# Adapter weights from one table, slot tables on GpSimd, shares moved between VectorE, ScalarE and GpSimd, and a new order at the front of TensorE

**Profile.** One profiled execution on the slowest core, in us unless ns is written; L12 is line 12 of the kernel. 1 busy time (PEld: TensorE's weight loads), 2 busy tenths in 40 slices (PEclk: granted clock), 3 DMA queues, 4 the chain that ended last, 5 costly groups with the idle time before them and its releaser, 6 DMA issues.

```text
span 84.4 us, 1639 instructions
## 1 busy us (share of the span) xinstructions
PE 78.0 (92%) x458; PEld 65.3 (77%) x458; DVE 62.3 (74%) x176; ACT 50.5 (60%) x116; POOL 44.7 (53%) x88
## 2 busy tenths in 40 slices
PE   4999969999978999999999899999999999999950
PEld 1377747778847999888999688888999898999820
DVE  4368799999699365556399976369768998489970
ACT  6000585696995999696798273554726645376310
POOL 4892599998666198886677300000002895029700
PEclk9999999999999999999999999999999999999999
DMA  0565836999989880000000000000000000210004
GB/s 1 142 160 103 228 81 196 329 317 345 315 250 262 247 278 33 0 0 0 0 8 0 0 0 0 0 0 0 0 8 0 4 0 0 66 59 3 8 0 124
DMA packets 12030, 7.53 MB, mean 89 GB/s; under 512 B 2380, under 2 KB 10848, under 8 KB 12020
## 3 DMA queue, kind: packets, MB, share of 16 engines
q1 hardware_dynamic: 10784, 6.76, 27.3%
q10 hardware_dynamic: 1076, 0.59, 2.5%
q0 software_dynamic: 160, 0.06, 0.5%
HBM read 5.84 MB, written 0.52 MB: 75 GB/s over the span
## 4 chain that ended last, share of the span: by engine, by line
PE 64%; DVE 14%; issue 7%; POOL 7%; ACT 4%; DVEq 1%; ACTq 0%
PE bank L1017 9%; PE bank L1014 8%; PE bank L1015 8%; PE bank L969 7%; PE bank L970 7%; PE bank L971 7%; PE bank L1048 4%; DVE hl L769 4%; POOL prod L499 3%; PE bank L925 2%; DVE z L738 2%; DVE xs L758 2%; PE bank L1042 2%; ACT hh L564 2%; PE bank L1022 2%
## 5 line engine op out<-in xcount | busy, mean ns | idle before, releaser
L769 DVE SCALAR_TENSOR_TENSOR hl<-bank,hh 128x256 fp32r<-128x256 f32 (+2 forms) x60 | 31.4, 526 | 13.0 <-ACT hh L564 12.5
L564 ACT ACTIVATE hh<-bank 128x256 fp32r<-128x256 f32 (+2 forms) x60 | 28.0, 469 | 17.1 <-PE bank L971 15.4
L469 POOL TENSOR_TENSOR wl<-w_raw,wh 128x512 fp32r<-128x512 f32 x18 | 23.0, 1292 | 7.7 <-ACT wh L557 7.6
L1017 PE MATMUL bank<-hl,wh 128*128 128x256 f32 (+2 forms) x60 | 20.5, 342 | 0.3 <-DVE hl L769 0.3
L1014 PE MATMUL bank<-hh,wh 128*128 128x256 f32 (+2 forms) x60 | 19.8, 330 | 0.0
L1015 PE MATMUL bank<-hh,wl 128*128 128x256 f32 (+2 forms) x60 | 19.6, 326 | 0.0
L1017 PEld LDWEIGHTS bank<-hl,wh 128*128 128x128 f32 x60 | 11.3, 189 | 2.7 <-DVE hl L769 1.9
L1014 PEld LDWEIGHTS bank<-hh,wh 128*128 128x128 f32 x60 | 11.4, 189 | 0.9
L1015 PEld LDWEIGHTS bank<-hh,wl 128*128 128x128 f32 x60 | 11.4, 190 | 0.7
L499 POOL TENSOR_TENSOR prod<-mix,g 128x512 f32<-128x512 f32 x2 | 2.2, 1118 | 17.9 <-DVE g L808 17.9
L557 ACT ACTIVATE wh<-w_raw 128x512 fp32r<-128x512 f32 x18 | 11.3, 626 | 0.0
(11 more groups left out here) (116 smaller groups left out, 112.7 us busy)
## 6 DMA issues: line engine op xcount, KB each, us to landing
w_raw<-in_L_cond_expert_wi_dram SPq DMA_DIRECT2D x6, 256.0 KB, 4.4
w_raw<-in_L_cond_expert_wo_dram SPq DMA_DIRECT2D x6, 256.0 KB, 4.7
x_in<-in_x_dram SPq DMA_DIRECT2D x2, 256.0 KB, 3.5
w_raw<-in_L_cond_share_wi_dram SPq DMA_DIRECT2D x2, 256.0 KB, 3.8
w_raw<-in_L_cond_share_wo_dram SPq DMA_DIRECT2D x2, 256.0 KB, 4.0
xs<-x1hl SPq DMA_DIRECT2D x4, 128.0 KB, 3.9
x1hl<-xs SPq DMA_DIRECT2D x4, 128.0 KB, 2.7
out_dram<-o_sb SPq DMA_DIRECT2D x4, 128.0 KB, 1.9
```

Of the source, the lines that this page charges most:

```text
L469: nc.gpsimd.tensor_tensor(wl[:, k, w, :], w_raw[:, k, buf(w), :], wh[:, k, w, :].bitcast(f32), ALU.subtract).then_inc(s_wl[w], 1)
L564: nc.scalar.activation(packed(hh[:, u % NBUF, :], r), packed(h_ps[u % NBUF][:, :], r), ACT.Relu).then_inc(s_hh, 1)
L769: nc.vector.scalar_tensor_tensor(out=packed(hl[:, u % NBUF, :], r), in0=packed(h_ps[u % NBUF][:, :], r), scalar=0.0, in1=packed(hh[:, u % ...
L1017: nc.tensor.matmul(dst, wh[:, 1, w, chunk], lo, start=False, stop=(c == FC - 1)).then_inc(s_mm2, 1)
```

**Timings so far.**

- median of 3 runs: 86.39 us (86.28 to 86.41)
- the profiled execution: its own time: 86.35 us
- its span: 84.4 us
- TensorE busy: 78.0 us (92%)
- VectorE busy: 62.3 us (74%)
- ScalarE busy: 50.5 us (60%)
- GpSimd busy: 44.7 us (53%)
- share of TensorE in the chain that ended last: 64%
- granted TensorE clock over the span: 1.00
- moved by DMA: 7.53 MB

**Reference program.**

```python
# step 1: an adapter per sequence, picked by language; L=10, A=32
h = relu(einsum('bsh,bha->bsa', x, W1[lang]) + b1[lang])
a = x + einsum('bsa,bah->bsh', h, W2[lang]) + b2[lang]
x = x + layernorm(a) * gamma[lang] + beta[lang]
# step 2: three shared MLPs s0,s1,s2 (128->512->128) and two experts per sequence
out_a = relu(x @ expert_wi[kind])   @ expert_wo[kind]
out_b = relu(x @ expert_wi[kind+1]) @ expert_wo[kind+1]
e = out_a * wa + out_b * wb               # wa, wb from softmax(gate_vecs / 0.1)
g = softmax(relu(concat(e[:,0], s0[:,0], s1[:,0], s2[:,0]) @ gate_w1) @ gate_w2)
x = x + e*g0 + s0*g1 + s1*g2 + s2*g3
```

**Modification.**

- W1 of all ten languages comes in one transfer, `W1t` (128 partitions x 10 x 32), as SP's third transfer. ScalarE copies the slice of each sequence to `W1s` (`pick_adapters`, 8 instructions). The 8 transfers of W1 are gone. SP alone issues the 8 of W2, with the first shared weights between them; the second products wait pair by pair.
- gamma, beta and b1 are loaded by ScalarE's queue, first thing.
- `window_tables` moves from VectorE to GpSimd, as a tree of three additions. `sort_by_type` stays on VectorE and loses `of_type`, which comes later.
- `add_beta` of the first half moves from GpSimd to ScalarE (4 instructions); the second half stays on GpSimd.
- The low parts of sequences 4 to 7 move from VectorE to GpSimd (`placed_low`), between the low parts of the weights.
- `even_part` moves from VectorE to ScalarE, in the same units.
- GpSimd's second `weights_low` waits until the low parts of x1 of the first half are done. Softmax of the gate vectors moves from unit 8 to 15 and 17.
- TensorE: the columns of gamma and beta ahead of the residuals, the second adapter products of the first half ahead of the transposes of the second half, those of the second half into the opening products, and the slot starts are read later.

The diff, cut to its core:

```diff
+        def load_adapters(engine, langs, h):
             engine.wait_ge(s_zero, 1)
-            for j, lang in zip(js, langs):
-                n, i = divmod(h * HB + j, PAIR)
+            for b in range(h * HB, (h + 1) * HB):
+                n, i = divmod(b, PAIR)
                 engine.dma_start(W2z[A * i:A * i + A, n, i, :],
-                                 W2[bass.ds(lang, 1), :, :].rearrange("l a d -> (l a) d")).then_inc(s_w2[h], 16)
+                                 W2[bass.ds(langs[b], 1), :, :].rearrange("l a d -> (l a) d")).then_inc(s_w2[n], 16)
...
+            sp.dma_start(W1t[:, :, :], W1.rearrange("l d a -> d l a")).then_inc(s_w1, 16)
...
-            load_adapters(sp, 0, (0, 1))
-            load_adapters(sp, 1, range(HB))
+            langs = loaded(sp, "lang", lang_p[0:1, :], [L - 1] * B)
+            load_adapters(sp, langs, 0)
+            load_wi(sp, 0, share_wi[0, :, :])
+            load_wo(sp, 0, share_wo[0, :, :])
+            load_adapters(sp, langs, 1)
...
+            sp.wait_ge(s_xsl, HB)
...
+            def window_tables():
+                pool.wait_ge(s_steps, sum(len(at) for at in STEPS.values()) + 2)
+                pool.wait_ge(s_sorted, 1)
+                link(nc.gpsimd.tensor_tensor(taken[:, :, :, :], steps[:, :, :, :],
+                                             reached[:, :, :].unsqueeze(2).to_broadcast([P, 2, NQ, NK]), ALU.mult))
+                for n in (4, 2, 1):
+                    link(nc.gpsimd.tensor_tensor(taken[:, :, :, 0:n], taken[:, :, :, 0:n], taken[:, :, :, n:2 * n], ALU.add))
+                link(nc.gpsimd.tensor_tensor(tab[:, B:].rearrange("p (w s i) -> p s w i", w=2, s=2),
+                                             taken[:, :, :, 0].rearrange("p s (w i) -> p s w i", w=2),
+                                             taken[:, :, :, NK - 1].rearrange("p s (w i) -> p s w i", w=2), ALU.add))
+                pool.wait_ge(s_sorted, 2)
+                nc.gpsimd.tensor_copy(tab_i[:, :], tab[:, :]).then_inc(s_tab, 1)
+                pool.wait_ge(s_tab, 1)
+            def add_beta():
                 pool.wait_ge(s_colsc, 1)
-                pool.wait_ge(s_xtc[h], 1)
-                for b in range(h * HB, (h + 1) * HB):
+                pool.wait_ge(s_xtc[1], 1)
...
+            def placed_low(n):
+                pool.wait_ge(s_x1h, n + 1)
+                for b in range(n * PAIR, (n + 1) * PAIR):
+                    at = bass.ds(ranks[b], 1)
+                    nc.gpsimd.tensor_tensor(xs[:, at, 1, :], x1T[:, seq(b)].rearrange("p (a s) -> p a s", a=1),
+                                            xs[:, at, 0, :].bitcast(f32), ALU.subtract).then_inc(s_xsl, 1)
...
-            add_beta(0)
+            window_tables()
+            ranks = dict(zip(range(HB, B), loaded(pool, "rank", tab_i[0:1, HB:B], [B - 1] * HB)))
             weights_low(0, (0,))
+            pool.wait_ge(s_x1l, PAIRS // 2)
             weights_low(0, (1,))
-            add_beta(1)
+            add_beta()
             weights_low(1)
-            for w in SET_ORDER[2:6]:
+            weights_low(SET_ORDER[2], (0,))
+            placed_low(2)
+            weights_low(SET_ORDER[2], (1,))
+            placed_low(3)
+            for w in SET_ORDER[3:7]:
                 weights_low(w)
             sequence_weights()
-            for w in SET_ORDER[6:]:
+            for w in SET_ORDER[7:]:
...
+            act.dma_start(par_l[:, 0, :], gamma).then_inc(s_gb, 16)
+            act.dma_start(par_l[:, 1, :], beta).then_inc(s_gb, 16)
+            act.dma_start(b1_l[:, :], b1).then_inc(s_b1in, 16)
             act.wait_ge(s_one, 1)
             nc.scalar.activation(one[:, 1:2], one[:, 0:1], ACT.Sqrt)
-            act.dma_start(b1_l[:, :], b1).then_inc(s_b1in, 16)
             act.wait_ge(s_lang, 16)
-            load_adapters(act, 0, (2, 3))
-            load_wi(act, 0, share_wi[0, :, :])
-            load_wo(act, 0, share_wo[0, :, :])
+            langs = loaded(act, "lang", lang_p[0:1, :], [L - 1] * B)
+            def pick_adapters(h):
+                act.wait_ge(s_w1, 16)
+                for b in range(h * HB, (h + 1) * HB):
+                    nc.scalar.activation(W1s[:, b:b + 1, :], W1t[:, bass.ds(langs[b], 1), :],
+                                         ACT.Copy).then_inc(s_w1c[h], 1)
...
+            def even_part(b):
+                act.wait_ge(s_out, FIRST_SLOT + len(SIZES))
+                act.wait_ge(s_wseq, 1)
+                nc.scalar.activation(mix[:, 0, seq(b)].rearrange("p (a s) -> p a s", a=1),
+                                     es[:, 0, bass.ds(ranks[b], 1), :], ACT.Copy,
+                                     scale=w_seq[:, 0, b:b + 1]).then_inc(s_ec_even, 1)
...
+            pick_adapters(0)
+            add_beta((0, 1))
             adapter_relu(0)
+            add_beta((2, 3))
+            pick_adapters(1)
+            standard_deviation(0)
             act.wait_ge(s_xt, 2)
             nc.scalar.activation(xT[:, cols(1)], xt_ps[1][:, :], ACT.Copy).then_inc(s_xtc[1], 1)
-            act.wait_ge(s_tab, 1)
-            table = loaded(act, "table", tab_i[0:1, HB:place(SLOTS, 0)],
-                           [B - 1] * HB + [B - size(k) for k in range(SLOTS)])
-            ranks, starts = dict(zip(range(HB, B), table)), table[HB:]
-            standard_deviation(0)
+            standard_deviation(1)
             weights_high(0, 0)
-            standard_deviation(1)
             adapter_relu(1)
-            weights_high(0, 1)
             x1_high(0)
             x1_high(1)
+            weights_high(0, 1)
+            act.wait_ge(s_tab, 1)
+            ranks = dict(zip(range(HB, B), loaded(act, "rank", tab_i[0:1, HB:B], [B - 1] * HB)))
...
+                if u == 2:
+                    ranks.update(zip(range(HB), loaded(act, "rank_", tab_i[0:1, 0:HB], [B - 1] * HB)))
+                    starts = loaded(act, "start", tab_i[0:1, place(0, 0):place(SLOTS, 0)],
+                                    [B - size(k) for k in range(SLOTS)])
+                if u == 15:
...
-            sort_by_type()
-            window_tables()
             dve.wait_ge(s_cols, 1)
             nc.vector.tensor_copy(cols_c[:, :, :].rearrange("p n b -> p (n b)"), cols_ps[:, 0:2 * B]).then_inc(s_colsc, 1)
+            sort_by_type()
...
+            types()
...
+                        adapter_out(1)
...
-            residual(0)
-            residual(1)
             pe.wait_ge(s_gb, 32)
             for n in range(2):
                 mm = nc.tensor.matmul(cols_ps[:, n * B:(n + 1) * B], par_l[:, n, :], onehot[0:L, :],
                                       start=True, stop=True)
             mm.then_inc(s_cols, 1)
+            residual(0)
             adapter_in(0)
+            residual(1)
+            adapter_out(0)
             transpose_x(1)
-            adapter_out(0)
             residual(2)
-            starts = load_starts(pe)
             adapter_in(1)
             transpose_z(0)
             residual(3)
             transpose_z(1)
-            adapter_out(1)
+            starts = load_starts(pe)
```

More of the change, by code:

```diff
@@ L217, in conditional_residual_mlps @@
         s_x = [sem(f"s_x_half{h}") for h in range(NH)]
-        s_w1 = [sem(f"s_w1_half{h}") for h in range(NH)]
-        s_w2 = [sem(f"s_w2_half{h}") for h in range(NH)]
+        s_w1 = sem("s_w1")
+        s_w1c = [sem(f"s_w1c_half{h}") for h in range(NH)]
+        s_w2 = [sem(f"s_w2_pair{n}") for n in range(PAIRS)]
         s_wi = [sem(f"s_wi{w}") for w in range(SETS)]
@@ L241, in conditional_residual_mlps @@
         s_y = sem("s_y")
-        s_xb = sem("s_xb")
+        s_xb = [sem(f"s_xb_half{h}") for h in range(NH)]
         s_stat = sem("s_stat")
@@ L250, in conditional_residual_mlps @@
         s_x1l = sem("s_x1l")
+        s_xsl = sem("s_xsl")
         s_wh = [sem(f"s_wh{w}") for w in range(SETS)]
@@ L260, in conditional_residual_mlps @@
         s_seqno = sem("s_seqno")
+        s_types = sem("s_types")
         s_steps = sem("s_steps")
+        s_sorted = sem("s_sorted")
         s_tab = sem("s_tab")
@@ L441, in _ @@
                                     base=0, pattern=[[-1, P]], channel_multiplier=1).then_inc(s_ident, 1)
-            pool.dma_start(par_l[:, 0, :], gamma).then_inc(s_gb, 16)
-            pool.dma_start(par_l[:, 1, :], beta).then_inc(s_gb, 16)
             pool.wait_ge(s_zero, 1)
@@ L535, in standard_deviation, with add_beta @@
                 nc.scalar.activation(deviation[:, b], mv[:, b, 1], ACT.Sqrt, bias=eps[:, :]).then_inc(s_dev, 1)
+            def add_beta(bs):
+                act.wait_ge(s_colsc, 1)
+                act.wait_ge(s_xtc[0], 1)
+                for b in bs:
+                    nc.scalar.activation(xT_beta[:, seq(b)], xT[:, seq(b)], ACT.Identity,
+                                         bias=cols_c[:, 1, b:b + 1]).then_inc(s_xb[0], 1)
             def adapter_relu(h):
@@ L628, in _ @@
                         slot_output(r - 1)
+                for b in E_AT.get(u, ()):
+                    even_part(b)
```

(7 more changed lines are left out.)

58 lines of the change are left out of this document (18 added, 40 removed).

**After the run.** Change in run time: -0.89%.

The changed kernel takes 85.84 us (median of 18 runs, 85.52 to 88.74) beside 86.41 us for the kernel before on the same chips. The ratio is 0.9911, 95% interval 0.9884 to 0.9939: 0.8 us faster by this ratio, between 0.5 and 1.0; the two medians lie 0.57 us apart. The forecast was 85.5 us. The profiled execution took 85.84 us with a span of 83.9 us (before 86.35 and 84.4). Some executions of every kernel here run a part of TensorE's front at about half speed and are mostly 1.8 to 3 us longer; the ratios leave the longest out, but the profiled executions of e2, e3, e6, e8 and e10 are of this kind, so of these mostly distances are read.

What follows compares the result with a forecast made beforehand. TensorE, busy in 92% of the span, was taken as the bound; 0.6 us gained at unit 8 and 0.3 us in the slots took 86.35 us to 85.45, so 85.5 us as median; range 84.9 to 87.0 us.

Steps and rivals of the forecast that it cites:

- Front: TensorE's opening stretch: adapter products 0.8 us earlier, at 7.15 us; opening at 13.3 us instead of 13.93.
- the late table: Rival, chance 0.27: W1 table lands at x's packet rate, adapter products start at 8.5 us, time 86.75 us.
- What the table is worth: W1 in one transfer: can't gain more than 0.8 us at the adapter products, TensorE being busy until then.
- The register read: TensorE's read of slot starts, 1.0 us ahead of the opening products, was to use up the front's gain.
- GpSimd's chain: GpSimd's subtractions and beta from 14.25 us decide: unit 4 at 19.2 us, unit 8 at 25.1, 0.6 us gained.
- The slots: Even parts moved to ScalarE: 0.3 us booked as gained, ends 0.6 us gained and 0.4 us lost.
- The end: Behind the slots nothing is touched and TensorE is full, so gains at unit 8 and slots reach the end.
- The held VectorE: Rival, chance 0.08: of_type held 1.27 us by a GpSimd subtraction, TensorE waits at unit 0, time 85.7 us.

Runs made afterwards that it cites:

- e2: Changed kernel with the low parts of sequences 4 to 7 back on VectorE, behind unit 5: 85.15 us, ratio 0.9851.
- e3: Changed kernel with twelve added one-element memsets on VectorE that do no work for the result: 85.00 us, ratio 0.9834.
- e6: Changed kernel with twelve added one-element copies on ScalarE at its start: 86.12 us, ratio 0.9944.
- e8: e3 with the first adapter weights by eight transfers again, in place of the table and ScalarE's eight copies: 87.59 us, ratio 1.0086.
- e10: e8 with both residual products of the first half ahead of the adapter products: 87.21 us, ratio 1.0068.
- e7: e3 with TensorE's read of the slot starts back ahead of the second half's first adapter products: 85.24 us, ratio 0.9843.
- e4: Changed kernel with GpSimd's beta instructions split around its first low part of the second weights: 86.12 us, ratio 0.9948.
- e11: The edits of e2, e3 and e4 together on the changed kernel: 85.73 us, ratio 0.9873.
- e9: e3 with GpSimd's second low part not held back and ScalarE's second high part right behind its relu: 84.76 us, ratio 0.9801.
- e1: Changed kernel with the eight even parts back on VectorE in the same units: 85.52 us, ratio 0.9886.
- e5: Kernel before the change with the same twelve one-element memsets on VectorE as e3: 86.56 us, ratio 0.9992.
- e12: e9 with SP's copies of sequences 0 to 3 issued ahead of the fourth slot's weights: 84.53 us, ratio 0.9757.

**Why the prediction was right, and where it wasn't.**

The direction and the places of the two gains were right. That the size came out too is in part luck: two errors of opposite sign.

- **Front.** Adapter products at 7.15 us foretold, 7.07 measured; statistics 9.06 and 9.04; opening 13.3 and 13.46; its end 15.6 and 15.83. The table's 1280 packets started between 3.5 and 4.8 us, at about the rate of the earlier trace rows and not at that of x, so the late table, my slower rival at 0.27, did not occur: ScalarE's copies start at 5.68 us, where 5.9 was foretold. A copy lasts 0.22 us, but they overlap: four take 0.59 us, where 1.0 was booked.
- **What the table is worth.** I took it for 0.8 us at the adapter products. In the changed kernel, where SP also issues all of W2 and the shared weights, it is worth about 2 us (e8, e10), and one cause is that six more issues of some 0.46 us on SP stand ahead of the copies that unit 8 waits for. I had counted what the table puts into SP's queue and not what it takes out.
- **The register read.** "The gain of the front has gone into the read" was too harsh. The traces of e7 and of the kernel after show that the read costs 0.35 us at the opening, and that in its old place the last unit is 0.24 us later.
- **GpSimd's chain.** Start 14.25 us foretold and measured, unit 4 19.2 and 19.23, small subtractions 0.46 us each, as foretold, unit 8 25.1 and 25.01: -0.6 foretold, -0.7 measured. e4 and e11 show the mechanism from both sides: the small subtractions late on GpSimd put unit 8 late, and on VectorE they are held again. What the prediction left out is the copies of sequences 0 to 3. The last one lands at 24.64 us in the kernel after, and wherever TensorE waited for that landing, unit 8 started 0.30 us behind it (e8, e9, e10; also e1, 25.09 and 25.39, and e7, 24.97 and 25.27). That makes 24.94 us here, only 0.07 ahead of the 25.01 us at which TensorE came: that the wait not thought of cost nothing is luck.
- **The slots.** -0.3 was booked between ends of 0.6 gained and 0.4 lost, and -0.66 was measured. This term was mis-sized: ScalarE, 11.21 of 13.40 us busy, never kept TensorE waiting there (no wait of TensorE from 38.7 to 52.1 us), and with the even parts back on VectorE the whole gain was gone again (e1).
- **The end.** The step that failed is "Nothing behind the slots is touched, and TensorE is full there, so what unit 8 and the slots gain or lose is what the end gains or loses." The end lost 0.64 to 0.86 us (last packet, span). The number of instructions on VectorE and all times had changed, and with them the place of a fetch of VectorE's instructions, which now fell into the last store. e3, e5 and e6 show that it is this fetch: moved by a pad on VectorE, the loss goes; the same pad does nothing where no fetch lies there, nor does one on ScalarE.

Without the fetch the kernel would have been at 85.0 us (e3), and the forecast of 85.5 us would have been 0.5 us too high, by the slots and unit 8. With it, it is 0.3 us too low.

The held VectorE did not occur where it was foretold: `of_type` ran at 13.96 us in 0.17 us, ahead of the subtraction. But it occurred elsewhere. The scaling of the gate vectors, 12 columns behind unit 7, met the subtractions of GpSimd behind its new low parts and lasted 1.28 us, where it took 0.25 us before:

```profile
25.91 1.28 DVE L761 TENSOR_SCALAR gv<-gv 128x12 f32<-128x12 f32 x1
```

```profile
24.51 2.64 POOL L486 TENSOR_TENSOR wl<-w_raw,wh 128x512 fp32r<-128x512 f32 x2
```

The low part of unit 8's hidden tile stands behind it on VectorE, and TensorE's product with that starts at 27.98 us, 0.25 late. In the five traces in which the instruction is held from 0.89 us behind the start of unit 8 (the kernel after, e2, e3, e6, e7) TensorE needs 19.86 to 19.89 us from unit 8 to the second product of unit 25. In the seven others of the changed kernel, where it is not held, or from an earlier point, it needs 19.60 or 19.61. The kernel before needs 19.86 us too: it loses 0.26 us between units 11 and 14, where the softmax sum stood that the change moved to unit 17; no run tests whether that is the cause. The prediction booked nothing for either, and they cancel.

What stays open: why a fetch of one packet delays the last store by 0.65 us, when by the row of DMA packets it holds one of 16 DMA engines for 0.45 us (0.7% of 16 engines over 4 us); and how the part of e8's and e10's loss ahead of unit 4 divides between the later weights and TensorE's clock.

**What to carry to other kernels.**

When an edit gains on the compute engines and not in the time, compare the landing of the last store: an instruction fetch inside it cost 0.7 to 0.8 us here, and a dozen one-element instructions moved it. Count the DMA issues that an edit takes out of a queue, here 0.46 us each, as carefully as those that it puts in, and follow them to the transfer that an engine waits for last. Keep VectorE instructions that read only SBUF away from long GpSimd instructions, however small they are: 12 columns were held about as long as 128. Those that read one input from a PSUM bank were not held here.

**What the runs showed of the hardware that was not expected.**

- An 8 KB instruction fetch that starts 1.15 to 1.36 us behind the issue of the last store puts its last packet at 2.11 to 2.13 us instead of 1.46 to 1.49 (three traces against eleven). Twelve more instructions on VectorE moved it by 5.8 us against that issue.
- A transfer of 1280 rows of 128 bytes, issued at 1.67 us behind a 256 KB transfer, was there at 5.68 us. ScalarE copies 128x32 from it in 0.22 us, four in 0.59.
- Beside a GpSimd subtraction of 1.27 us, VectorE instructions with two SBUF inputs are held up to its end and end 0.1 to 0.3 us behind it (the first of L812 in e9, 1.13 us instead of 0.41; the last of L811 in e11, 1.40 us instead of 0.28), and so are instructions with one SBUF input and an SBUF output (the even part in e1, 1.38 us instead of 0.27; the gate vectors in the kernel after, 1.28 us). One with a PSUM input is not (x1T in e9, 1.23 us for four). By the Trainium skill, page "GPSIMD Engine Reference", section "Specifications", it is VectorE's two-input SBUF and two-port work that contends; the rows agree.
- After 1.29 us without work for TensorE the granted clock was 0.54 and 0.60 in the next two stretches of 2 us (e8). In e2, e3, e6 and e10 the rows show a clock of 1.00 from 8 to 10 us, and yet the eight adapter products there took 1.07 us instead of 0.63: the row of the clock alone doesn't tell TensorE's pace, the length of a known product does.
- From the landing of the last copy to TensorE's first product that waited for it 0.30 us passed in five traces (e1, e7, e8, e9, e10); from the end of the last low part on GpSimd or VectorE to that product 0.35 or 0.36 us (e4, e12; the kernel before, e11).
